# PEER loop: routing matrix built in two runs, products in SBUF, two expert banks, a lead of 19 slots

### Which function is being tuned?

```python
sim = jnp.einsum('pbnhd,hkpd->pbnhk', q, keys)
s, i = jax.lax.top_k(sim, k)                       # k = 8 of 64, for x and y
all_scores = (sx[..., :, None] + sy[..., None, :]).reshape(b, n, h, k * k)
scores, pk = jax.lax.top_k(all_scores, k)
idx = jnp.take_along_axis(all_idx, pk, axis=-1)
o = jnp.einsum('bnd,bnhkd->bnhk', inputs, key_in[idx])
o = gelu(o) * softmax(scores)
return jnp.einsum('bnhk,bnhkd->bnd', o, key_out[idx])
```

### Which lines change?

- `build` runs twice a tile rather than four times, each run with two quarters over four banks (`psA` doubles). Its matmuls are the same.
- `product` writes to one of four SBUF buffers and not back to its PSUM bank. `high` and `low` read that buffer. A bank is free for the next experts once `product` has read it. Expert banks go from 3 to 2, the two output accumulators share one bank.
- Of the 8 `low` of a tile, 3 (groups 0, 6, 7) go from VectorE to GpSimd.
- The quantities for the one-hots are written twice side by side, so that `turn` takes 4 matmuls and not 8.
- `LEAD` goes from 4 to 3 tiles, and VectorE, ScalarE and GpSimd run in cycles shifted by 3 slots against the groups: the top-k of a tile begins 19 slots ahead of its experts, where it was 24.
- In `peer0` the raw pieces of `key_out` are loaded into the space of `A`, 16 at once where there were 4 buffers.

```diff
-    LEAD = 4
+    LEAD = 3
+    SHIFT = 3
+    PRELOADED = 4
...
-            cat = b.sb("cat", [P, NC, HK], F16)
+            cat = b.sb("cat", [P, NC, 2, HK], F16)
...
-            raw_out = b.sb("raw_out", [P, RING, JG * P])
+            raw_out = (A[:].rearrange("p v j n -> p (v j n)").rearrange("p (i n) -> p i n", n=PIECE) if SPLIT_KEYS
+                       else b.sb("raw_out", [P, RING, PIECE]))
...
-            BANKS = 3
+            POOL_LOWS = (0, 6, 7)
+            PRODS = 4
+            prod = b.sb("prod", [P, PRODS, JG * P])
+            BANKS = 2
             psO = b.ps("psO", [P, BANKS, 512])
-            psA = b.ps("psA", [P, 2, 512])
+            psA = b.ps("psA", [P, NB // 2, 2, 512])
             psS = b.ps("psS", [P, 512])
-            psX = b.ps("psX", [P, 2, 512])
+            psX = b.ps("psX", [P, 2, D])
...
+            cycles = range(-LEAD, NT + 1)
+            def slot_of(c, s):
+                return (c, s - SHIFT) if s >= SHIFT else (c - 1, s - SHIFT + NG)
...
-                        wait_count(pe, low_ready, NG * t + g + 1 - BANKS)
+                        before = NG * t + g - BANKS
+                        if before >= 0:
+                            pe.wait_ge(prod_ready, before + 1)
...
-                            for s in range(2):
-                                mm = pe.matmul(psS[64 * s:64 * s + 64, n * P:(n + 1) * P], cat[:, n, :], ident16[:],
-                                               start=(n == 0), stop=True, skip_group_check=True)
+                            mm = pe.matmul(psS[:, n * P:(n + 1) * P], cat[:, n].rearrange("p s k -> p (s k)"), ident16[:],
+                                           start=(n == 0), stop=True, skip_group_check=True)
...
                     for t in steps:
                         for g in range(NG):
-                            if g % 2 == 1 and has(t + 1):
-                                build(t + 1, g // 2)
+                            if g == 6 and has(t + 1):
+                                build(t + 1, 0)
                             if has(t):
                                 experts(t, g)
-                            if g == 1 and has(t + 2):
-                                turn(t + 2)
...
-                            if g in (3, 5) and has(t + LEAD):
-                                similarities(t + LEAD, g // 5)
+                            if g in (1, 3) and has(t + LEAD):
+                                similarities(t + LEAD, g // 2)
+                            if g == 6 and has(t + 2):
+                                turn(t + 2)
+                            if g == 7 and has(t + 1):
+                                build(t + 1, 1)
...
-                        dve.tensor_tensor(bank(t, g), bank(t, g),
+                        dve.tensor_tensor(product_of(t, g), bank(t, g),
...
-                        act.activation(GP[:, g % RING, 0, :], bank(t, g), ACT.Copy).then_inc(high_ready, 1)
+                        act.activation(GP[:, g % RING, 0, :], product_of(t, g), ACT.Copy).then_inc(high_ready, 1)
...
+                            if has(t) and g not in POOL_LOWS:
+                                low(t, g)
```

More of the change, by code:

```diff
@@ L185, in peer_ffn @@
         shift = c.sb("shift", [P, S])
[L187 removed]
+        RT = PRELOADED + 1
         yTp = c.sb("yTp", [P, RT, 2, DH, P], F16)
@@ L516, in peer_ffn @@
                 b.sem(n) for n in ("o_done", "gelu_done", "prod_ready", "high_ready", "prod_used", "x_added"))
-            low_ready = b.sem("low_ready")
+            low_ready, pool_low_ready = b.sem("low_ready"), b.sem("pool_low_ready")
             consts = b.sem("consts")
-            out_in = [b.sem(f"out_in{k}") for k in range(RING)]
+            RAWS = PIECES if SPLIT_KEYS else RING
+            out_in = [b.sem(f"out_in{k}") for k in range(RAWS)]
             out_high, out_low = b.sem("out_high"), b.sem("out_low")
-            SPLITS = {(1 - LEAD, 3): 3, (1 - LEAD, 4): 3, (1 - LEAD, 5): 2, (1 - LEAD, 6): 2, (1 - LEAD, 7): 2,
-                      (2 - LEAD, 3): 2, (2 - LEAD, 4): 2}
-            assert sum(SPLITS.values()) == PIECES and JG * P == PIECE
             if SPLIT_KEYS:
@@ L539, in peer_ffn, with pieces @@
                 odd_dst = lambda part, i: ewp[:, part, i // EP, (i % EP) * PIECE:(i % EP + 1) * PIECE]
[L540 to L544, removed]
+                HIGHS = {(c, 7): 1 for c in range(1, ODD + 1)}
+                LOWS = {(c + 1, 3): 1 for c in range(1, ODD + 1)}
+            assert sum(HIGHS.values()) == sum(LOWS.values()) == ODD and JG * P == PIECE
+            def pieces(table, c, s):
+                first = sum(n for at, n in table.items() if at < (c, s))
+                return range(first, first + table.get((c, s), 0))
             steps = range(-LEAD, NT)
+            cycles = range(-LEAD, NT + 1)
+            def slot_of(c, s):
+                return (c, s - SHIFT) if s >= SHIFT else (c - 1, s - SHIFT + NG)
             def has(t):
@@ L552, in bank, with pool_lows, own_lows, product_of @@
                 return psO[:, (NG * t + g) % BANKS, :]
+            def pool_lows(t, g):
+                return len(POOL_LOWS) * t + sum(k <= g for k in POOL_LOWS)
+            def own_lows(t, g):
+                return NG * t + g + 1 - pool_lows(t, g)
+            def product_of(t, g):
+                return prod[:, (NG * t + g) % PRODS, :]
             with nc.Block() as block:
@@ L595, in third_lefts, with low @@
                         ins.then_inc(third_left_ready, 1)
[L597 to L609, removed]
+                    def low(t, g):
+                        pool.wait_ge(high_ready, NG * t + g + 1)
+                        pool.tensor_tensor(GP[:, g % RING, 1, :], product_of(t, g), GP[:, g % RING, 0, :], ALU.subtract
+                                           ).then_inc(pool_low_ready, 1)
@@ new lines, in odd_low @@
+                    def odd_low(c, s):
+                        for i in pieces(LOWS, c, s):
+                            pool.wait_ge(out_high, i + 1)
+                            pool.tensor_tensor(odd_dst(1, i), raw_out[:, i % RAWS, :], odd_dst(0, i),
+                                               ALU.subtract).then_inc(out_low, 1)
+                    for c in cycles:
+                        u, v = c + 2, c + 1
+                        for s in range(NG):
+                            t, g = slot_of(c, s)
+                            if s == 0 and has(c):
+                                right_low(c, 1)
+                                right_high(c, 1)
+                            if s == 2:
+                                if has(t):
+                                    low(t, 6)
+                                if has(u):
+                                    sums(u)
+                                if has(t):
+                                    low(t, 7)
+                            odd_low(c, s)
+                            if s == 4:
+                                if has(t):
+                                    low(t, 0)
+                                if v > 0 and has(v):
+                                    third_lefts(v)
@@ L677, in combine, with build @@
                         mm.then_inc(prod_used, 1)
-                    def build(v, q):
-                        h = q // (NB // 2)
-                        if q == 2:
+                    def build(v, h):
+                        pe.wait_ge(left_ready, (NB - 1) * v + 2 + h)
+                        if h == 1:
                             pe.wait_ge(third_left_ready, v + 1)
-                        else:
-                            pe.wait_ge(left_ready, (NB - 1) * v + min(q, 2) + 1)
                         pe.wait_ge(right_ready, 2 * v + h + 1)
[L688 to L691, removed]
-                                for s in range(2):
[L693 to L696, removed]
+                        wait_count(pe, A_ready, NB * v + (NB // 2) * h)
+                        for q in range(NB // 2):
+                            for n in range(MQ):
+                                m = q * MQ + n
+                                for part in range(2):
+                                    for s in range(2):
+                                        rows = slice(64 * s, 64 * s + 64)
+                                        mm = pe.matmul(psA[:, q, s, n * NJ:(n + 1) * NJ], left[rows, h, m, :],
+                                                       right[rows, h, part, m, :], start=(part == 0), stop=(part == 1))
+                            mm.then_inc(built, 1)
                     def similarities(u, half):
@@ L804, in index_values @@
                         act.activation(topf[:].rearrange("p k r -> p r k"), topi[:], ACT.Copy).then_inc(topf_ready, 1)
[L806 to L811, removed]
+                    for c in cycles:
+                        u, v = c + 2, c + 1
+                        for s in range(NG):
+                            t, g = slot_of(c, s)
                             if has(t):
```

(91 more changed lines are left out.)

96 lines of the change are left out of this document (42 added, 54 removed).

### Where does the old version spend its time?

One profiled execution on the slowest core, in us unless ns is written; L12 is line 12 of the kernel. 1 busy time (PEld: TensorE's weight loads), 2 busy tenths in 40 slices (PEclk: granted clock), 3 DMA queues, 4 the chain that ended last, 5 costly groups with the idle time before them and its releaser, 6 DMA issues. The chain is left out here.

```text
span 2450.0 us, 76381 instructions; the slowest of 8 cores (2437.8 to 2450.0 us)
## 1 busy us (share of the span) xinstructions
PE 2173.7 (89%) x31238; PEld 1610.9 (66%) x31238; DVE 2100.3 (86%) x6809; ACT 1457.5 (59%) x2410; POOL 1125.9 (46%) x1208
## 2 busy tenths in 40 slices
PE   3379999999999999957999875799999989769997
PEld 3168888888888888923565553688888974333333
DVE  7799999999999999559898947999999857668874
ACT  3657777777777777454666433677777641127772
POOL 2575666666666666212343432766666600011110
PEclk8679999999999999977999987899999989879998
DMA  8511000000000000020000025000000000031100
GB/s 220 143 39 76 7 7 10 7 7 7 7 7 10 7 7 3 2 60 1 1 1 1 1 61 170 9 16 16 16 7 7 3 2 1 22 89 43 48 18 9
DMA packets 62013, 71.63 MB, mean 29 GB/s; under 512 B 31264, under 2 KB 53856, under 8 KB 60256
## 3 DMA queue, kind: packets, MB, share of 16 engines
q1 hardware_dynamic: 60824, 65.18, 9.3%
q10 hardware_dynamic: 840, 1.57, 0.3%
HBM read 47.55 MB, written 19.19 MB: 27 GB/s over the span
## 5 line engine op out<-in xcount | busy, mean ns | idle before, releaser
L593 POOL TENSOR_SCALAR peer0b_left<-peer0b_iota,peer0b_ixT 128x128 f16<-128x128 f16 x512 | 432.5, 862 | 215.0 <-PE peer0b_psA L694 215.0
L657 PE MATMUL peer0b_psO<-peer_yTp,peer_keyin 128*128 128x128 f16 x6144 | 388.5, 220 | 0.0
L674 PE MATMUL peer0b_psX<-peer_keyout,peer0b_GP 128*128 128x256 f16 x3072 | 377.0, 273 | 0.0
L657 PEld LDWEIGHTS peer0b_psO<-peer_yTp,peer_keyin 128*128 128x128 f16 x6144 | 356.6, 98 | 19.0
L674 PEld LDWEIGHTS peer0b_psX<-peer_keyout,peer0b_GP 128*128 128x128 f16 x3072 | 288.8, 98 | 31.7
L593 POOL TENSOR_SCALAR peer1b_left<-peer1b_iota,peer1b_ixT 128x128 f16<-128x128 f16 x256 | 218.4, 871 | 99.5 <-PE peer1b_psA L694 99.5
L753 ACT ACTIVATE peer0b_psO<-peer0b_psO 128x512 f32<-128x512 f32 x256 | 149.2, 583 | 165.5 <-PE peer0b_psO L657 164.4
L759 ACT ACTIVATE peer0b_GP<-peer0b_psO 128x512 f16<-128x512 f32 x256 | 152.6, 596 | 91.1 <-DVE peer0b_psO L846 88.4
L657 PE MATMUL peer1b_psO<-peer_yTp,peer_keyin 128*128 128x128 f16 x3072 | 194.0, 220 | 0.0
L846 DVE TENSOR_TENSOR peer0b_psO<-peer0b_psO,peer0b_A 128x512 f32<-128x512 f32 x256 | 176.9, 691 | 17.3 <-ACT peer0b_psO L753 13.6
L853 DVE TENSOR_TENSOR peer0b_GP<-peer0b_psO,peer0b_GP 128x512 f16<-128x512 f32 x256 | 174.1, 680 | 17.8 <-ACT peer0b_GP L759 14.1
(11 more groups left out here) (437 smaller groups left out, 4676.7 us busy)
## 6 DMA issues: line engine op xcount, KB each, us to landing
peer_yTp<-yT_scratch SPq DMA_DIRECT2D x48, 128.0 KB, 2.1
all_x<-in_x SPq DMA_DIRECT2D x4, 1024.0 KB, 14.5
peer0a_raw<-in_key_inT SPq DMA_DIRECT2D x16, 256.0 KB, 5.0
yT_scratch<-peer0a_yTh SPq DMA_DIRECT2D x16, 256.0 KB, 5.3
peer0b_raw_out<-in_key_out SPq DMA_DIRECT2D x16, 256.0 KB, 3.6
keys_scratch<-peer_keyin SPq DMA_DIRECT2D x2, 2048.0 KB, 7.9
keys_scratch<-peer_keyout SPq DMA_DIRECT2D x2, 2048.0 KB, 7.7
peer_keyin<-keys_scratch SPq DMA_DIRECT2D x2, 2048.0 KB, 14.2
```

The costliest lines, as they stand in the source:

```text
L593: ins = pool.tensor_scalar(left[:, 1, n, :], iota128[:], ixT[:, v % 2, n:n + 1], None, ALU.is_equal)
L657: mm = pe.matmul(bank(t, g)[:, j * P:(j + 1) * P], keyin[:, kp, at:at + P], yTp[:, t % RT, yp, h, :], start=(j == 0 and h == 0 and n == 0) ...
L674: mm = pe.matmul(psX[:, t % 2, 0:D], GP[:, g % RING, gp, j * P:(j + 1) * P], keyout[:, kp, jj * D:(jj + 1) * D], start=(jj == 0 and n == 0 ...
```

### How long did it take before?

| | us |
|---|---|
| time, median of 3 runs | 2485.02 (2447.73 to 2540.56) |
| the profiled execution's own time | 2451.75 |
| its span, slowest core | 2450.0 |
| PE busy | 2173.7 (89%) |
| DVE busy | 2100.3 (86%) |
| ACT busy | 1457.5 (59%) |
| POOL busy | 1125.9 (46%) |

### What did the forecast say?

TensorE was taken to set the pace in both loops. Savings of 17 us in its own work and 18 us in the fills made 35 off the profiled 2452, about 2417, stated as 2422 us for a possibly disturbed median, between 2380 and 2475.

### Did it help?

Slower: a run takes 1.9% more time than it did.

The changed kernel is slower: ratio 1.0191 of the time before, 95% interval 1.0158 to 1.0223. Its profiled execution took 2497.93 us (span 2496.2 us) where the one before took 2451.75. The plain medians, 2541.76 us of four runs against 2466.38 us of four, lie further apart because executions in which one die ran at a lower clock are in them; the ratio leaves those out.

The account below looks back on a forecast made before the run.

Parts of the forecast that it names:

- TensorE is full, so its own savings count and nothing else does: Both loops: TensorE sets the pace, a tile near 28 us; relief of VectorE buys only slack.
- no gap for a wait: Both loops: TensorE's blocks start one right behind the other, 24 expert matmuls 1.34 us, a build 0.90 us.
- a term of -17 us: Both loops: TensorE saves 0.35 us a tile, about 0.2 from the turn and 0.15 from fewer build changes, times 48 tiles.
- VectorE gives up three lows: Both loops: three lows of about 0.68 us a tile, less some 0.5 for doubled small writes, not on the path.
- GpSimd has room for three lows: Both loops: GpSimd, busy 170 of 260 us, can take the lows that VectorE gives up.
- The fill shrinks by 11.5 us in each layer: Ahead of each layer's first experts: five slots fewer at 2.3 us, 23 us in both, taken as 18.
- the tail has room: Last tiles: work moved out of the fill goes there, where VectorE has room; no cost in us given.
- The strongest way to the other side: Loops: bank waits, ScalarE copies or VectorE's uneven slots cost TensorE 1.5 us a tile, 72 us, about 2490; over 2% slower 0.14.

### Why was the prediction wrong?

The forecast was 2422 us, between 2380 and 2475, from 35 us saved. The kernel came out 1.9% slower. **The main cause:** packing the four short builds of a tile into two runs and shortening the lead from 24 to 19 slots closed a loop of dependences through four engines that is 29.07 us long, 0.8 us more than the 28.3 us of work that had set the pace. Neither of the two parts was undone alone, so their shares are not known. VectorE's one-hot of the right half, GpSimd's two multiplications, the second build, ScalarE's copies and the next gelu now follow each other without slack; before, GpSimd had ended 7.1 us ahead of the build. In mid-loop the tiles cost 26.5 us more in all (23.1 us in tiles 4 to 27 of the first layer, 3.4 in tiles 0 to 11 of the second). Of the 23.1 us some 18 are the longer steady tile, and most of the rest goes with stops of TensorE behind the packed builds for which no semaphore is to be seen. The last three measured tiles of the two layers cost another 15.7 us, the first four of the first layer 11.4, and the fills gave back 11.6. With four moves in the order of the work (`add_x` directly behind the product, the right one-hot first, one copy behind the gelu, four stores one group later) the same changed kernel took 1.002 times the time before, and a tile 28.42 us.

Point by point:

- *TensorE is full, so its own savings count and nothing else does.* This is the step that failed. The savings came (a double build 1.70 us instead of 1.80, a turn 0.22 instead of 0.35, from start to start), but "no gap for a wait" in the old trace was taken as a property of TensorE and not of the old order of work. The change moved the dates at which TensorE needs other engines' results. In the sum, a term of -17 us should have been one of +26.5.
- *VectorE gives up three lows, about 1.5 us a tile after the doubled small writes.* It had 27.9 us of work a tile (256.7 of 260 us at 28.3 us a tile) and kept 27.6 (247.0 of 260 at 29.07). Its five remaining lows grew from 0.68 to 0.92 us, because the product now lies in SBUF beside GpSimd's reads. So the relief was 0.3 us, and VectorE's slots from a tile's first product to the start of the right one-hot, 18.6 us with 0.3 us of waits, are the longest link of the loop.
- *GpSimd has room for three lows.* By busy time it had, 208 of 260 us. But its share in the loop grew too: the second multiplication of the right half from 1.93 to 2.38 us, one part of the one-hots from 0.87 to 0.94 us each.
- *The fill shrinks by 11.5 us in each layer, 18 together, and the tail has room.* The first layer's fill gave 9.7 us. The second layer's gave next to nothing: from the last gelu of one loop to the first of the other 509.4 us before, 507.5 after. And the tail cost more than that. The last three measured tiles took 77.5 us before in both layers, and 85.9 and 84.8 after. VectorE did have room there by busy time (64.2 of 86 us on the slowest core of the first layer), but from there to the end of the loop TensorE waited 5.7 us, for `add_x` and for GpSimd's right half. That the top-k and the one-hots now stand five slots later, inside these tiles, is the likely reason; no run tested it. With 11.6 us won in the fills and 15.7 lost in the tails, a part of which is the longer loop, the shorter lead is worth about nothing here.
- *The strongest way to the other side: experts wait for the product two groups back, and ScalarE's three copies stand ahead of the next gelu, 1.5 us a tile, 2490 us.* The time was right and the second half of the reason too, as the copies are 2.2 us of the loop: with the last of them moved behind the gelu, and `add_x` already moved up, a tile fell from 29.07 to 28.65 us. TensorE was not seen waiting for a bank, so half of the reason named was not the one. The range still ended at 2475 us, below this way's own price.
- *Not in the prediction at all:* TensorE's stops behind the packed builds, for which the profile shows no semaphore. In the first four tiles they reach 3.1 to 4.6 us beside the 2 MB stores of the split keys, and these tiles cost 11.4 us more. With the stores one group later the four tiles took 5.0 us less where `add_x` alone had been moved, and 9.2 us less where `add_x` and the right one-hot had. In mid-loop the stops are 6 to 7 us a core, and no move tried removed them.

The first theory after the result, that sharing a bank between the two output accumulators was the loss, was wrong as well. The wait of 0.96 us was the plainest line of the new trace, and moving `add_x` out of its way left the tile at 29.07 us on most cores. In the kernel before, the same wait put in alone cost 1.1% (a tile of 28.9 to 29.1 us instead of 28.3). Both are true: two constraints of nearly the same length stood side by side, and taking away one shows the other.

What stays open: how the 0.8 us would split between VectorE's slower lows, the packed builds and the shorter lead. VectorE is part of the loop, so they are not apart; a kernel with all lows on VectorE, with the products back in PSUM, with four builds or with the old lead was not measured. Nor was the tail changed alone.

### What carries over to other kernels?

When the traced engine has no gaps, its rows give the floor of the new time, not the time: for each producer that the change packs or delays, or whose result it makes needed earlier, walk once round the loop of dependences through all engines and add it up. A wait is removed only if no other of the same length stands beside it, so judge a repair by the length of the period and not by the line that vanished. A shorter pipeline lead can save in the fill and pay in the tail: here 11.6 us won and 15.7 lost. And short matmuls packed into longer runs can stop TensorE for want of something that no semaphore shows: here such stops came with the packed builds, and the kernel with four short builds had none in mid-loop.

### What did the runs show of the hardware?

A VectorE `tensor_tensor` with both inputs in SBUF and GpSimd's `tensor_tensor` slow each other. The low of slot 0 takes 1.62 us beside GpSimd's multiplication, against 0.68 us in slots with no such company; the same operation reading PSUM, before the change, took 0.67 us beside it. The other way round, GpSimd's multiplication went from 1.93 to 2.84 us when VectorE's one-hot started just ahead. The groups of the changed kernel, 420 to 680 us (last columns: busy us, mean ns; idle before):

```profile
L916 DVE TENSOR_TENSOR peer0b_GP<-peer0b_prod,peer0b_GP 128x512 f16<-128x512 f32 x44 | 40.3, 915 | 2.5 <-ACT peer0b_GP L807 2.5
L607 POOL TENSOR_TENSOR peer0b_right<-peer0b_right,peer0b_catT 128x1024 f16<-128x1024 f16 x9 | 21.4, 2379 | 0.0
```

The Trainium skill, page "SBUF — State Buffer", section "Who interferes with whom", says that a VectorE instruction with two SBUF inputs contends with a GpSimd instruction that reads SBUF, and that issue order decides who blocks. These traces agree on both.

TensorE can stop for 4 us with no semaphore in sight. The longest stops lay beside a 2 MB store, one or two blocks behind a build of 128 matmuls that start 13 ns apart; with the store moved by one group one of the two shrank to 0.7 to 1.6 us and the other went. Shorter stops, up to 2.2 us, stand behind the same build in mid-loop without a store; the kernel before, with builds of 64 matmuls, has none there. The trace has the packets of the DMA queue that the profile calls `instruction`. On all eight cores each of the changed kernel's stops of 0.8 us or more without a semaphore (45 between 150 and 1000 us) ended 1.2 to 1.6 us behind the end of a 16 KB packet of this queue. In the two long stops of the slowest core that packet started only 2.0 and 1.5 us after TensorE had stopped. The Trainium skill, page "Runtime: NRT & Kernel Launch", section "Instruction fetch mechanics", says that each engine's instructions are fetched by DMA in blocks of 256 and that the cost is mostly hidden. The packets fit a TensorE that ran out of instructions and went on when a block had come; if so, the cost was not hidden here. That the store delayed the fetch fits the late start of the two packets, and was not tested apart.

After a short wait of TensorE the granted clock sometimes fell, where it had stayed at 1.00 all through the old loop. With `add_x` moved alone, in one tile, after a wait of 1.19 us (stretch and length, then busy PE, PEld, DVE, ACT, POOL, clock):

```profile
527.00:529.00 2.00, 1.69 (x128) 1.70 (x128) 2.00 (x17) 1.67 (x3) 2.00 (x3) 1.00 0.05 12
529.00:531.00 2.00, 2.00 (x28) 1.99 (x22) 2.00 (x21) 1.98 (x5) 1.26 (x2) 0.57 0.00 0
```

24 expert matmuls then took 2.34 us instead of 1.34. A wait of 1.18 us two tiles later had no such effect: the clock stayed at 1.00 and the next 24 expert matmuls took 1.35 us. In tiles 4 to 27 the clock was low for 10 to 34 us a core with `add_x` moved alone and for 0 to 7 us in the changed kernel. The mean of a tile is 29.50 us in the one and 29.28 in the other, above the 29.07 us that most tiles take; in the changed kernel it lies above on the three cores whose clock never fell too, so there the stops without a semaphore carry most of it.
